# A four-layer graph network on eight cores: layer 0 rebuilt, the 17-tap weights split in quarters, ten attention heads biased by GpSimd

### What does this kernel compute?

```
# for each graph; every layer: x = layernorm(x + layer(x))
# layer 0
norm  = (adj.sum(-1) + 1e-6) ** -0.5
f_hom = norm * (adj @ (norm * (x @ theta)))
f_het = x @ W_h
gate  = sigmoid(x @ W_t + b_t)
out   = elu(gate * f_hom + (1 - gate) * f_het)
# layer 1
out   = relu(((1 + eps) * x + adj @ x) @ W1 + b1) @ W2 + b2
# layer 2
c     = relu(bn1(conv1(x)))                       # 1 tap
x_conv = relu(bn2(conv2(c)) + x)                  # 17 taps along the nodes
s     = x @ w_se.T + b_se
A     = exp(-|s_i - s_j|^2) * adj
x_nmp = A @ relu(x @ w_msg.T + b_msg)
out   = gru([x_conv, x_nmp], x)
# layer 3, 8 heads of 16
scores = q @ k.T / 4 + adj * W_e[h];  -inf where adj == 0
out   = (softmax(scores) @ v) @ W_o.T
```

### What does the change do?

- Loads: theta alone comes first, then x transposed, adj and adj transposed of graph 0, and then W_h, W_t and the bias; the bias is one row instead of a row of zeros and bias.
- Layer 0: two projections, hom (2 x 128 columns, one bank) and het with gate (2 x 256 columns, another bank); the gate's bias is put into the bank by a matmul with one contraction row. ScalarE takes the degree (a copy with an accumulator), copies het to SBUF, and reads the gate from PSUM; x - 1 moves from ScalarE to GpSimd.
- VectorE's memsets run first; what needs the batch-norm roots is a step of its own, later. On GpSimd the first degree's root goes ahead of the batch-norm roots.
- conv2's weights are split in four parts (4, 4, 4 and 5 taps) instead of two (9 and 8); the matmuls' halves are 8 and 9 taps.
- Heads (2,6), (2,7) and (3,0) to (3,7) have no seed: GpSimd computes `-W_e[h] * adj + mask` in two passes of 512 columns to an SBUF tile of its own, and the shift adds that instead of the mask. The matmuls start the banks themselves; the two matmuls that primed the borrowed banks are gone.
- The step lists of all engines are reordered.

```
+EDGED = ((BATCH-2, 6), (BATCH-2, 7), (BATCH-1, 0) ... (BATCH-1, 7))   # spelled out
-TAP_HALVES = [range(0, TAPS // 2 + 1), range(TAPS // 2 + 1, TAPS)]
-CONV2_PARTS = [slice(taps.start * D, taps.stop * D) for taps in TAP_HALVES]
+TAP_PARTS = [range(0, 4), range(4, 8), range(8, 12), range(12, TAPS)]
+TAP_HALVES = [range(0, 8), range(8, TAPS)]
+CONV2_PARTS = [slice(taps.start * D, taps.stop * D) for taps in TAP_PARTS]
 # loads
+            load_consts(0, D, "w0_hom")
             load("xT", xT_in[:, 0], xT[0], 0)
-            load_consts(0, START["ident"], "w0_const")
             load_adj(0)
+            load_adjT(0)
+            load_consts(D, START["ident"], "w0_het")
             load_consts(START["ident"], LAYER_START, "front_const")
             load_x(0)
-            load_adjT(0)
 # GpSimd
+            def edge_bias(a, h):
+                place = EDGED.index((a, h))
+                if place == 0:
+                    pool.wait_ge(ready["minus_we"], 1)
+                pool.wait_ge(loaded["adj"][a], 16)
+                pool.wait_ge(ready["mask"], a + 1)
+                pool.tensor_scalar(edge[:, place], adj_in[:, a].rearrange("p t m -> p (t m)"), minus_we[:, h:h + 1], 1.0,
+                                   ALU.mult, ALU.mult).then_inc(ready["edge_part"], 1)
+                pool.wait_ge(ready["edge_part"], place + 1)
+                pool.tensor_tensor(edge[:, place], edge[:, place], mask[:, a % 2], ALU.add).then_inc(ready["edge"], 1)
+            def front_less1(g):
+                pool.tensor_scalar(x_less1[:, g % 2], x_in[:, g], -1.0, None, ALU.add).then_inc(ready["x_less1"], 1)
             setup()
+            degree_norm(0)
             batch_norm_roots()
-            degree_norm(0)
...
             residual_bias(1)
             split_conv2(0)
+            split_conv2(1)
+            split_conv2(2)
             degree_norm(3)
-            split_conv2(1)
+            split_conv2(3)
...
 # ScalarE
+            def degree(g):
+                act.wait_ge(loaded["adj"][g], 16)
+                wait(act, "deg", T * g)
+                for t in range(T):
+                    act.activation(adj_copy[:, t], adj_in[:, g, t], ACT.Copy, accum_out=deg[:, g, t:t + 1]).then_inc(ready["deg"], 1)
+            def front_het(g):
+                act.wait_ge(ready["het_p"], g + 1)
+                wait(act, "mixed", g - 1)
+                by_tile = het_bank(g)[:].rearrange("p (t c) -> p t c", t=T)
+                act.activation(het[:, g % 2], by_tile[:, :, 0:D], ACT.Copy).then_inc(ready["het"], 1)
 # VectorE, the order around the second layer of graph 0
             gin_out(0)
-            front_het(2, 1)
+            gin_norm(0)
             front_norm(1)
             split_weights(0)
-            gin_norm(0)
-            split_weights(1)
-            split_weights(2)
             split_x2T(0)
+            masks(0)
             gin_sum(1)
+            embeddings(0)
+            split_weights(1)
...
 # VectorE, shift
+                if (a, h) in EDGED:
+                    dve.wait_ge(ready["edge"], EDGED.index((a, h)) + 1)
+                    bias = edge[:, EDGED.index((a, h))]
+                else:
+                    dve.wait_ge(ready["mask"], a + 1)
+                    bias = mask[:, a % 2]
 # TensorE
+            def project_hom(g):
+                for t in range(T):
+                    last = pe.matmul(score[0][:, t * D:(t + 1) * D], xT_in[:, g, t * P:(t + 1) * P], const("w0", 0, D), start=True, stop=True)
+                last.then_inc(ready["hom_p"], 1)
+            def project_het(g):
+                for t in range(T):
+                    lo = t * 2 * D
+                    pe.matmul(het_bank(g)[:, lo + D:lo + 2 * D], ones[:], const("bt_row")[0:1], start=True, stop=True)
+                    last = pe.matmul(het_bank(g)[:, lo:lo + 2 * D], xT_in[:, g, t * P:(t + 1) * P], const("w0", D, 2 * D),
+                                     start=False, stop=True, skip_group_check=True)
+                last.then_inc(ready["het_p"], 1)
 # TensorE, scores
+                seeded = (a, 2 * pair) not in EDGED
+                if seeded:
+                    pe.wait_ge(ready["seeded"], HEADS * a + 2 * pair + 2)
+                else:
+                    wait(pe, "shifted", freed(a, pair))
```

More of the change, by code:

```diff
@@ L39 @@
 EPS = 1e-5
+EDGED = tuple((a, h) for a in (BATCH - 2, BATCH - 1) for h in range(HEADS) if (a, h) >= (BATCH - 2, HEADS - 2))
 DVE_KEEPS = ((3, 7), (3, 7), (1, 3, 5, 7), (1, 3, 5, 7))
@@ L113, in gnn_stack_kernel @@
         hom_in = sb("hom_in", [P, 2, T, D])
-        gate_het = sb("gate_het", [P, 2, T, 2 * D])
+        ones = sb("ones", [1, P])
+        het = sb("het", [P, 2, T, D])
         gate_tanh = sb("gate_tanh", [P, 2, T, D])
@@ L171, in gnn_stack_kernel @@
         v_one = sb("v_one", [P, T, HEADS, ROWS])
+        edge = sb("edge", [P, len(EDGED), T * N])
         lowest = sb("lowest", [P, HEADS, T])
@@ L190, in gnn_stack_kernel, with het_bank, freed, seeds_before @@
         att = bank("att_bank")
+        def het_bank(g):
+            return (score[1], att)[g % 2]
         def score_bank(a, h):
             return (score + [la, lc])[h % 4] if a == BATCH - 1 else score[h % 2]
-        def freed(a, h):
-            return T * (HEADS * a + h - (3 if a == BATCH - 1 and h >= 4 else 1))
+        def freed(a, pair):
+            return T * (HEADS * a + 2 * pair - (2 if a == BATCH - 1 else 0))
         def turn_bank(a, h):
             return lb if a == BATCH - 1 and h % 2 else turned
+        def seeds_before(a, h):
+            return sum((b, k) not in EDGED for b in range(a + 1) for k in range(HEADS) if (b, k) < (a, h))
         def kept(a, h):
@@ L210, in gnn_stack_kernel @@
         products = """
-            w0_const front_const layer_const split_const conv2_loaded w_hi w_lo conv2_hi conv2_lo setup_dve setup_chain minus_half minus_we bn_var bn_rstd stored
-            deg deg_eps norm x_less1 proj0 hom_in gate_het gate_tanh agg0 hom_het gated mixed mixed_exp relu_part
+            w0_hom w0_het front_const layer_const split_const conv2_loaded w_hi w_lo conv2_hi conv2_lo setup_dve setup_chain minus_half minus_we bn_var bn_rstd stored
+            deg deg_eps norm x_less1 ones hom_p het_p hom_in het gate_tanh agg0 hom_het gated mixed mixed_exp relu_part
             x1 x1_pT x1T agg1 hT hid_p hidT out1_p x1_b2
@@ L356, in _ @@
             layer_norm(2, 3)
+            edge_bias(3, 0)
+            edge_bias(3, 1)
             layer_norm(3, 1)
+            edge_bias(3, 2)
+            edge_bias(3, 3)
+            edge_bias(3, 4)
+            edge_bias(3, 5)
+            edge_bias(3, 6)
+            edge_bias(3, 7)
             layer_norm(3, 2)
@@ L496, in seed @@
                     act.wait_ge(ready["k_lo"], a + 1)
[L497 to L500, removed]
+                wait(act, "shifted", T * (HEADS * a + h - 1))
                 act.wait_ge(loaded["adj"][a], 16)
@@ L527, in keep_oT @@
                 act.activation(oT_all[:], att[:, 0:N], ACT.Copy).then_inc(ready["oT_all"], 1)
+            degree(0)
             front_hom(0)
             front_gate(0)
-            front_less1(0)
+            front_het(0)
             front_exp(0)
-            front_less1(1)
+            degree(1)
             front_hom(1)
+            degree(2)
             keep_x1T(0)
             front_gate(1)
+            front_het(1)
+            hidden(0)
             front_exp(1)
-            hidden(0)
+            split_weights()
             front_hom(2)
-            split_weights()
-            front_less1(2)
+            front_gate(2)
             split_conv2(0)
+            keep_x2T(0)
+            degree(3)
+            front_het(2)
             split_conv2(1)
-            keep_x2T(0)
             keep_x1T(1)
             conv1_out(0)
-            front_less1(3)
-            front_gate(2)
+            split_conv2(2)
+            split_conv2(3)
             hidden(1)
             squares(0)
+            round_factors(0)
+            nearness(0)
             messages(0)
-            round_factors(0)
-            front_hom(3)
             front_exp(2)
-            nearness(0)
             conv_out(0)
             round_nmpT(0)
-            seed(0, 0)
+            front_hom(3)
+            keep_x2T(1)
             reset_gate(0)
-            front_gate(3)
-            keep_x2T(1)
             candidate(0)
@@ L569, in _ @@
             round_factors(1)
-            front_exp(3)
-            messages(1)
+            front_het(3)
+            seed(0, 0)
             round_keys(0)
             round_queries(0)
+            messages(1)
+            front_gate(3)
             seed(0, 1)
+            keep_values(0)
             nearness(1)
-            keep_values(0)
+            front_exp(3)
+            keep_x1T(2)
+            seed(0, 2)
             exponentials(0, 0)
-            seed(0, 2)
             seed(0, 3)
-            keep_x1T(2)
@@ L581, in _ @@
             exponentials(0, 1)
+            hidden(2)
+            conv_out(1)
```

(195 more changed lines are left out.)

257 lines of the change are left out of this document (111 added, 146 removed).

### Where does the old version spend its time?

The page is one execution under the profiler, slowest core; times in us unless marked ns, Lnnn a source line. Parts: engine busy times, 40 slices in busy tenths (PEclk is TensorE's granted clock), DMA queues, the critical chain, the costliest instruction groups (busy, mean ns, idle before and its releaser), DMA issues.

```text
span 164.1 us, 3063 instructions; the slowest of 8 cores (160.7 to 164.1 us)
## 1 busy us (share of the span) xinstructions
PE 134.1 (82%) x1011; PEld 112.2 (68%) x1011; DVE 120.9 (74%) x397; ACT 110.4 (67%) x244; POOL 31.5 (19%) x58
## 2 busy tenths in 40 slices
PE   0745785496998999999999999999999698699740
PEld 0251662486997998886997888999777565478420
DVE  0379489949878898888967768987879957656641
ACT  0132349144648287999977997989999789977400
POOL 0221707508024210041400002140010400000202
PEclk9999699879999999999999999999999879956996
DMA  4999970000000000000000000001000000100001
GB/s 99 273 290 295 313 250 4 0 0 4 0 0 2 4 0 0 2 4 0 0 0 4 0 0 8 2 0 32 4 0 0 0 6 0 32 0 0 8 30 32
DMA packets 5664, 6.96 MB, mean 42 GB/s; under 512 B 400, under 2 KB 5264, under 8 KB 5520
## 3 DMA queue, kind: packets, MB, share of 16 engines
q1 hardware_dynamic: 5648, 6.77, 13.9%
HBM read 6.24 MB, written 0.52 MB: 41 GB/s over the span
## 4 chain that ended last, share of the span: by engine, by line
PE 63%; DVE 15%; ACT 10%; issue 5%; DMA 3%; POOL 1%; SPq 1%; POOLq 0%; DVEq 0%; ACTq 0%
PE layer_bank_b L1263 13%; PE turn_bank L1400 7%; PE score_bank L1380 5%; PE att_bank L1417 5%; PE turn_bank L1198 3%; DMA consts<-in_packed 3%; PE node_bank L1213 3%; PE node_bank L1179 3%; DVE x L768 3%; ACT weights L510 3%; PE node_bank L1228 2%; PE layer_bank_a L1294 2%; ACT weightsT L518 2%; DVE c_lo L859 2%; PE node_bank L1331 2%
## 5 line engine op out<-in xcount | busy, mean ns | idle before, releaser
L510 ACT ACTIVATE weights<-weights,lowest 128x256 f32<-128x256 f32 x64 | 28.1, 502 | 0.3 <-DVE lowest L957 0.2
L957 DVE CUSTOM_DVE_ANT_0 weights<-score_bank,mask 128x256 f32<-128x256 f32 x56 | 20.6, 420 | 3.7 <-PE score_bank L1380 2.5
L282 POOL TENSOR_SCALAR var_eps<-moments 128x2 f32<-128x2 f32 x16 | 3.6, 223 | 89.6 <-DVE moments L763 89.6
L1400 PE MATMUL turn_bank<-consts,weights 128*128 128x128 f32 x112 | 18.9, 295 | 1.7 <-ACT weightsT L518 1.2
L502 ACT ACTIVATE score_bank<-adj_in,minus_we 128x512 f32<-128x512 f32 x28 | 19.0, 688 | 0.4 <-issue 0.2
L1400 PEld LDWEIGHTS turn_bank<-consts,weights 128*128 128x128 f32 x112 | 13.4, 149 | 5.8 <-issue 2.8
L518 ACT ACTIVATE weightsT<-turn_bank 128x512 f32<-128x512 f32 x20 | 11.9, 593 | 5.3 <-PE turn_bank L1400 5.2
L1188 PE MATMUL score_bank<-consts,xT_in 128*128 128x384 f32 x16 | 8.6, 665 | 5.6 <-DMA consts<-in_packed 4.6
L284 POOL TENSOR_TENSOR rstd<-var_eps,minus_half 128x2 f32<-128x2 f32 x16 | 11.9, 742 | 1.3
L1263 PE MATMUL layer_bank_b<-c_lo,conv_hi 128*128 128x256 f32 x68 | 9.7, 289 | 1.4 <-DVE c_lo L859 1.4
L1179 PE MATMUL node_bank<-consts,x 128*128 128x128 f32 x24 | 5.5, 317 | 6.1 <-DVE x L768 6.1
(11 more groups left out here) (214 smaller groups left out, 379.2 us busy)
## 6 DMA issues: line engine op xcount, KB each, us to landing
weightsT<-in_conv SPq DMA_DIRECT2D x1, 1088.0 KB, 11.4
adj_in<-in_adj SPq DMA_DIRECT2D x4, 256.0 KB, 7.5
adjT_in<-in_adjT SPq DMA_DIRECT2D x4, 256.0 KB, 7.1
consts<-in_packed SPq DMA_DIRECT2D x1, 960.0 KB, 9.0
consts<-in_packed SPq DMA_DIRECT2D x1, 576.0 KB, 8.6
xT_in<-in_xT SPq DMA_DIRECT2D x4, 128.0 KB, 7.6
x_in<-in_x SPq DMA_DIRECT2D x4, 128.0 KB, 7.0
out<-result SPq DMA_DIRECT2D x4, 128.0 KB, 1.8
```

Of the source, the lines that this page charges most:

```text
L510: act.activation(cols, cols, ACT.Exp, bias=lowest[:, h, t:t + 1], scale=-1.0).then_inc(ready["weight"], 1)
L957: dve.tensor_tensor_reduce(out=weights[:, h % GH, cols], in0=score_bank(a, h)[:, cols], in1=mask[:, a % 2, cols], scale=1.0, scalar=HUGE, ...
L1400: last = pe.transpose(turn_bank(a, h)[:, k * N + t * P:k * N + (t + 1) * P], weights[:, h % GH, t * N + k * P:t * N + (k + 1) * P], const( ...
```

### How long did it take before?

| what | value |
|---|---|
| time, median of 3 runs | 166.93 us (165.96 to 167.27) |
| time of the profiled execution | 165.9 us |
| span of its slowest core (7) | 164.1 us; the eight cores 160.7 to 164.1 |
| mean granted clock of TensorE, by core | 0.928 to 0.948 |
| TensorE busy, matmul | 134.1 us, 82% |
| VectorE | 120.9 us, 74% |
| ScalarE | 110.4 us, 67% |
| GpSimd | 31.5 us, 19% |

### What was predicted before the run?

Chains of short steps bound the kernel before 60 us; late, TensorE and ScalarE share the limit. 0.7 + 2.4 + 1.0 - 1.0 + 2.4 = 5.5 us, from 166.9 to 161.4 us, range 156.5 to 166.8.

### Did it help?

New time over old: 0.970, so faster.

The changed kernel takes 161.26 us (median of 4 runs, 161.14 to 161.35), the kernel before 166.47 us (165.96 to 167.27). The ratio is 0.970 with a 95% interval of 0.966 to 0.974: 3.0% faster.

What follows compares the result with a forecast made beforehand.

Steps and rivals of the forecast that it cites:

- Late, forecast 2.4 us: Last stretch: ten fewer seeds free 6.8 us of ScalarE, about a third counts, 2.4 us faster; GpSimd nearly idle there.
- Middle, forecast 2.4 us for x2: Normalisations to x2, held by GpSimd's subtraction (3.22 us against 0.60), now go ahead of its quarters: 2.4 us faster.
- Middle, forecast 1.0 us for c_lo by quarters: c_lo, delayed about 2.0 us by GpSimd's subtraction, is held about 1.2 us by a quarter: 1.0 us faster.
- Start, forecast 0.7 us faster: Graph 0's first aggregation: earlier adjacency and later batch-norm root outweigh ScalarE's degree and projecting het first, 0.7 us faster.
- Given back, forecast 1.0 us: Middle: four degrees and four het copies on ScalarE, less four subtractions, and the bias matmuls cost about 1.0 us.
- The strongest way to slower: GpSimd's edge biases hold VectorE, ScalarE's copies delay the early chain: 169.5 us; slower by over 1% given 0.08.

### Why was the prediction right, and where its sum was wrong inside?

The prediction said 161.4 us, from five terms: 0.7 us at the start, 2.4 and 1.0 us in the middle, 1.0 us given back, 2.4 us late. Measured were 161.26 us, against 166.47 before. The main cause is two parts together. One is that ten heads' seeds (the write of `-W_e[h] * adj` into a score bank) no longer run on ScalarE but as a bias on GpSimd. The other is the middle: conv2's weights are split in quarters and the second layer's normalisation goes ahead of them. In the kernel before, the early biases on GpSimd alone gave 2.5 us, the middle alone 2.6, and both together 4.4 us, where the whole change gave 5.2. With the seeds put back into the changed kernel at their old places it took 166.59 us, the time of the kernel before, so that the rest of the change gave nothing there as long as the seeds stayed. One of the five terms missed, with the wrong sign; that the sum still met the time is in part luck, as is told below.

**Late, forecast 2.4 us: held.** The last y2T is the recurrent unit's output for the last graph, the end of its third layer. From it to the last result the cores at the full clock up to 150 us took 33.3 us before and 31.2 after, 2.1 us less. The argument was that ScalarE and TensorE share the limit there, so that a part of ScalarE's freed 6.8 us counts. With the seeds back in the changed kernel, ScalarE was busy for 11.76 of 12 us (138 to 150 us, core 0) and this stretch took 35.0 us or more. That share was read on core 7, whose clock was 0.80 to 0.89 in this stretch; on core 0, at the full clock, ScalarE was busy for 28.7 of the 30 us from 120 to 150 and TensorE for 24.6, so that ScalarE stood nearer to the limit than the prediction had it. The kernel before with the biases on GpSimd alone gained 1.2 us while its list let GpSimd start late, and VectorE waited 0.7 and 0.5 us for it; with the same biases placed earlier in GpSimd's list it gained 2.5 us. The intervals of these two gains overlap, but on cores at the full clock the stretch took at least 31.7 us with the late biases and 31.1 to 31.3 with the early ones. So a head's bias on GpSimd, 1.9 us, costs VectorE no wait only if it starts early, and the prediction, which took GpSimd to be nearly idle, did not ask when. In the changed kernel GpSimd was busy for 18.3 of the 30 us from 120 to 150.

**Middle, forecast 2.4 us for x2: held.** The forecast was that the normalisation which gives x2 had been held by GpSimd's subtraction of conv2's weights, 3.22 us for what else takes 0.60. In the kernel before with the middle part alone x2T_lo, the first rest made from x2, started 2.7 us earlier, 2.0 us were left of it at the last y2T, and the time fell by 2.6 us to 164.01 (the interval of the ratio allows 0.5 to 3.6 us). That the normalisation had been held was read rightly: it then took 1.12 us for four instead of 3.22 for two.

**Middle, forecast 1.0 us for c_lo by quarters: the size came, but not shown to be by quarters.** The forecast was that c_lo, the rest made from conv1's result, would be held less by quarters than by a half. In the same run c_lo gained nothing beyond what x2T_lo gave it, since VectorE's two w_lo subtractions met three quarters back to back and took 4.11 instead of 1.95 us. In the changed kernel, where the order also parts these, c_lo took 1.51 us instead of 2.59, but a later step of VectorE (gated) took 1.78 us where it takes 0.42 alone, so that the hold was moved more than shortened. The step behind c_lo did follow x2T_lo by 5.8 instead of 8.4 us. Of these 2.6 us 1.4 are ahead of c_lo and stand beside another clock: from x2T_lo to hT, a step of VectorE that waits for TensorE, it took 1.9 instead of 3.3 us, and the product with the adjacency in between took TensorE 1.03 us at a granted clock of 1.00 and 1.91 us at 0.50 (core 0). The prediction had no term for the clock. The Trainium skill, SBUF — State Buffer, "Who interferes with whom", says that a VectorE instruction with two SBUF inputs contends with a GpSimd instruction that reads SBUF. The traces agree: c_lo, two inputs in SBUF, took 2.59 us beside GpSimd's subtraction, and the like x2T_lo 0.41 without one.

**Start, forecast 0.7 us faster: wrong.** The first aggregation's result was used at 13.94 us (median of the cores) instead of 12.34, 1.6 us later. Part of the 1.6 is scatter between executions: in four variants of the kernel before, with the same start, it was used at 12.6 to 13.4 us, and in the changed kernel with the seeds back at 13.75. No trace of the changed kernel shows the 0.7 us. x2T_lo came 2.4 us later than in the run that had the middle part without the new layer 0 (32.30 and 29.89): 1.0 us of it stands ahead of the first aggregation's result, and 1.4 between the two, where the cause stays open. The prediction saw that TensorE must project het before it aggregates, but not when the weights for it land: it counted the adjacency that comes earlier and left out W_h and W_t behind it. On core 3 TensorE was idle for 2.7 us before the bias matmul, and bias and het then took 3.6 us ahead of the aggregation, while norm had been ready since 8.2 us. With that one load moved up, the kernel took 159.41 us, the bias matmul's idle time fell to 0.27 us, and the first aggregation's result was used at 12.22 us. The wait is written as "issue" in the trace, and only this run shows it to be the load's.

**Given back, forecast 1.0 us: something was, its cause open.** The forecast was that ScalarE's added degrees and copies and the bias matmuls cost that much. From x2T_lo to the last y2T the median core took 93.0 us before and 92.2 after, 0.8 us less. As the step behind c_lo had come 2.6 us nearer to x2T_lo, 1.8 us were lost again before the last y2T; no run shows whether the copies and matmuls took them.

So the sum met the time by errors that cancelled. Up to x2T_lo the first two terms promised 3.1 us and the changed kernel gained 0.3. Against this, the stretch behind x2T_lo, for which 1.0 and -1.0 were added up to nothing, gained 0.6 to 0.8, and the slowest core, which sets the time, came closer to the others. Its span was 1.95 us above the median of the eight before and 0.8 us after in the profiled executions, which is 1.1 us of the gain; over 21 executions of the kernel before and 4 of the changed one it was 2.0 and 0.8 us (medians). The prediction had no term for this. It goes with the clock late in the kernel. On core 5 before, the granted clock from 144 to 150 us was at the lower level:

```profile
144.00:150.00 6.00, 6.00 (x32) 5.45 (x31) 3.44 (x14) 3.91 (x11) 0.00 (x0) 0.50 0.00 0
```

and on the same core after:

```profile
144.00:150.00 6.00, 4.97 (x53) 2.93 (x51) 4.49 (x15) 3.99 (x10) 1.05 (x3) 1.00 0.00 1
```

The two cores before with this fall took 36.05 us from the last y2T to the last result, the six others 32.8 to 33.3. TensorE had been busy for 4.13 of the 6 us before the fall; core 0 of the same execution had 4.14 and kept its clock, though core 5 had also been at 0.83 and 0.88 from 126 to 138 us, where core 0 was at 1.00. Why one core falls and another not stays open, and so does whether the change keeps the clock up or only does so here.

The strongest way to slower, that GpSimd's biases hold VectorE, is there but small: x3T_lo took 1.3 us beside one of them and 0.43 before, and two final normalisations took 1.55 to 1.96 instead of 0.60 us.

What stays open: how much of the 5.3 us that the seeds cost in the new order is the place that they got there (that tail was also about 2 us longer than the one of before), what quarters alone do, which was not run by itself, and what the higher clock from 30 to 36 us (1.00 instead of 0.50 to 0.72) is worth at the end.

### What carries over to other kernels?

When work moves to an idle engine, look not at its busy share but at when its list lets it start: with the ten biases late in GpSimd's list VectorE waited for them and the last stretch took at least 31.7 us, with the same biases early 31.1 to 31.3. When a load order changes, put beside each new first step the landing time of all its operands; here the one left out cost 1.85 us, which reached the end whole. A sum that meets the time is no proof of its terms: compare a few steps along the trace, or run parts alone. A milestone of one core and one execution also carries the clock and the scatter of that execution, so compare cores at the same granted clock.

### What did the runs show of the hardware that was not expected?

VectorE and GpSimd, each with subtractions of two SBUF operands back to back, both grew longer: 4.11 instead of 1.95 us for the one, 5.50 instead of 3 x 1.27 = 3.8 us for the other. The two alone add up to about 5.8 us and together they took 5.5, as if they had taken turns (an estimate from these four numbers). Splitting the work of one into shorter pieces did not shorten the total wait while both had more to do.
